# Order of the first loads and projections in an attention layer: K and V ahead of Q, and biases spread by matmuls

## The edit

The loads from GpSimd's queue come in another order, with Wq behind the first parts of Wk and Wv and in three pieces (4096, 2048 and 2048 columns). The first four groups are K's two, V's and then Q's. Q's group runs tile by tile, where the others alternate tiles, waits for each piece, and signals each tile. VectorE marks when the halves of the first pair of heads are there; step 0 waits for that mark and for V's eviction. The biases of K and Q come as one row of 4 KB each; four matmuls with a row of ones spread them over 128 partitions in PSUM, and ScalarE copies them to SBUF. Three of the LANDED steps are smaller.

```diff
@@ -54,9 +54,9 @@
 
 
 
-PRO = [("q", 0, 0), ("v", 0, 0), ("kh", 0, 0), ("kh", 0, 1)]
+PRO = [("kh", 0, 0), ("kh", 0, 1), ("v", 0, 0), ("q", 0, 0)]
 URGENT = [("v", 0, 1), ("kh", 0, 2), ("kh", 0, 3), ("v", 0, 2), ("v", 0, 3)]
-LANDED = {("v", 0, 1): 2, ("kh", 0, 2): 11, ("v", 0, 2): 15, ("v", 0, 3): 20}
+LANDED = {("v", 0, 1): 2, ("kh", 0, 2): 8, ("v", 0, 2): 12, ("v", 0, 3): 15}
 
 WSUM = {("v", 1, 3): ("s", 0, 0), ("q", 2, 1): ("s", 0, 1)}
 ATT = (URGENT + [("q", 0, m) for m in range(1, 4)] + [("k", h, m) for h in range(1, 4) for m in range(4)]
@@ -345,10 +345,11 @@
             return E(nc.semaphore(name))
 
 
-        sW = {k: sem(f"sW{k}") for k in "qo"}
+        sW = {"o": sem("sWo")}
         sWk, sWv = [sem(f"sWk{i}") for i in range(2)], [sem(f"sWv{i}") for i in range(4)]
+        sWq = [sem(f"sWq{i}") for i in range(3)]
         sXT = [sem(f"sXT{i}") for i in range(3)]
-        sBias, sBias2 = sem("sBias"), sem("sBias2")
+        sBias, sBias2, sRow = sem("sBias"), sem("sBias2"), sem("sRow")
         sStg = [sem(f"sStg{i}") for i in range(SR)]
         sQ = [sem(f"sQ{i}") for i in range(QR)]
         sK = [sem(f"sK{i}") for i in range(4)]
@@ -361,13 +362,13 @@
         sX1T = [sem(f"sX1T{i}") for i in range(2)]
 
         pS, pV, pF, pW, pX = sem("pS"), sem("pV"), sem("pF"), sem("pW"), sem("pX")
-        pT = sem("pT")
-
-        aExp, aEv = sem("aExp"), sem("aEv")
+        pT, pB, pQ = sem("pT"), sem("pB"), sem("pQ")
+
+        aExp, aEv, aBias = sem("aExp"), sem("aEv"), sem("aBias")
 
         vInit, vEv, vO, vRec, vMul = sem("vInit"), sem("vEv"), sem("vO"), sem("vRec"), sem("vMul")
         vPrep, vGacc, vX1bf, vLn1, vY = sem("vPrep"), sem("vGacc"), sem("vX1bf"), sem("vLn1"), sem("vY")
-        vMv, vSt, vOwn = sem("vMv"), sem("vSt"), sem("vOwn")
+        vMv, vSt, vOwn, vQ = sem("vMv"), sem("vSt"), sem("vOwn"), sem("vQ")
 
         gInit, gBo, gB2, gVar, gRstd = sem("gInit"), sem("gBo"), sem("gB2"), sem("gVar"), sem("gRstd")
         blk = E(nc.Block())
@@ -392,9 +393,11 @@
 
             e.memset(mhalf[:, :], -0.5).then_inc(gInit, 1)
             load_xt(0)
-            load_cols("q", 0, 8192, sW["q"])
+            load_cols("k", 0, 4096, sWk[0])
             load_cols("v", 0, 2048, sWv[0])
-            load_cols("k", 0, 4096, sWk[0])
+            load_cols("q", 0, 4096, sWq[0])
+            load_cols("q", 4096, 2048, sWq[1])
+            load_cols("q", 6144, 2048, sWq[2])
             load_cols("v", 2048, 2048, sWv[1])
             load_cols("k", 4096, 4096, sWk[1])
             load_cols("v", 4096, 2048, sWv[2])
@@ -472,8 +475,8 @@
 
         @blk.sync
         def _(e):
-            e.dma_start(bk_bc[:, :], AP(bkh, 0, [[0, 128], [1, 1024]])).then_inc(sBias, 16)
-            e.dma_start(bq_bc[:, :], AP(bqh, 0, [[0, 128], [1, 1024]])).then_inc(sBias, 16)
+            e.dma_start(rec[0:1, :], AP(bkh, 0, [[1024, 1], [1, 1024]])).then_inc(sRow, 16)
+            e.dma_start(o_sb[0:1, :], AP(bqh, 0, [[1024, 1], [1, 1024]])).then_inc(sRow, 16)
             e.dma_start(bvc[:, :], bvh.ap()[:, :]).then_inc(sBias, 16)
             e.dma_start(b1c[:, :], b1h.ap()[:, :]).then_inc(sBias, 16)
 
@@ -672,10 +675,8 @@
             def group_inputs(G):
 
                 kind, h, i = GROUPS[G]
-                if kind in "kqv" and i == 0:
+                if kind in "kqv" and i == 0 or G == 0:
                     e.wait_ge(sXT[h % 3], 16 * (h // 3 + 1))
-                if kind == "q" and G == 0:
-                    e.wait_ge(sW["q"], 16)
                 if kind == "kh" and i % 2 == 0:
                     e.wait_ge(sWk[i // 2], 16)
                 if kind == "v" and h == 0:
@@ -765,6 +766,20 @@
                     elif kind == "f2" and kc % 4 == 3:
                         mm.then_inc(pW, 1)
 
+            def first_queries(G):
+
+                group_inputs(G)
+                for tile, out in enumerate(out_banks(G)):
+                    group_wait(G, tile)
+                    for kc in range(8):
+                        if kc == 0:
+                            e.wait_ge(sWq[tile], 16)
+                        if tile == 1 and kc == 4:
+                            e.wait_ge(sWq[2], 16)
+                        st, mv_ = proj_operands(G, tile, kc, 0, 128)
+                        mm = e.matmul(out, st, mv_, start=(kc == 0), stop=(kc == 7))
+                    mm.then_inc(pF if tile else pQ, 1)
+
             def last_group(G):
 
                 order = [(0, 0), (0, 1)] + [x for k in range(6) for x in ((0, k + 2), (1, k))] + [(1, 6), (1, 7)]
@@ -795,8 +810,9 @@
                     e.wait_ge(sQ[p % QR], 32 * (p // QR + (p % QR == 2)))
                 if p % NP == 0 and h >= 1 and r % 16 == 0:
                     e.wait_ge(sK[r // 16], 16 * h)
-                if s in (0, 4):
-                    e.wait_ge(vEv, TAKEN[GIDX["kh", 0, s // 4]] + 2)
+                if s == 0:
+                    e.wait_ge(vEv, TAKEN[GIDX["v", 0, 0]] + 2)
+                    e.wait_ge(vQ, 1)
                 if s == STEPS // 2:
                     e.wait_ge(vEv, TAKEN[GIDX["kh", 0, 3]] + 2)
                 m, fb = key_chunk(p, g)
@@ -841,8 +857,21 @@
                     last.then_inc(pV, 1)
                     done_units[0] += 1
 
-            for G in range(NPRO):
+            def bias_rows():
+
+                e.wait_ge(sRow, 2 * 16)
+                e.wait_ge(vInit, 2)
+                for row, out in ((rec, psO), (o_sb, psF)):
+                    for half in range(2):
+                        mm = e.matmul(out[:, half * 512:half * 512 + 512], ones[0:1, :],
+                                      row[0:1, half * 512:half * 512 + 512], start=True, stop=True)
+                    mm.then_inc(pB, 1)
+                e.wait_ge(aBias, 2)
+
+            bias_rows()
+            for G in range(NPRO - 1):
                 whole_group(G)
+            first_queries(NPRO - 1)
             fill = filler()
             for s in range(TOTAL + DRAIN):
                 if s < TOTAL:
@@ -862,6 +891,9 @@
         def _(e):
             e.wait_ge(vInit, 1)
             e.activation(warm[0:1, 8:16], warm[0:1, 0:8], AF.Exp)
+            for b, (dst, row) in enumerate(((bk_bc, psO), (bq_bc, psF))):
+                e.wait_ge(pB, b + 1)
+                e.activation(dst[:, :], row[:, :], AF.Copy).then_inc(aBias, 1)
             for s in range(TOTAL):
                 if s >= PTR and s % 2 == 0:
                     e.wait_ge(pV, value_count((s - PTR) // STEPS, (s - PTR) % STEPS // 2))
@@ -889,7 +921,7 @@
                 e.wait_ge(vOwn, own[0])
 
             e.memset(warm[0:1, 0:8], 0.0).then_inc(vInit, 1)
-            e.memset(ones[:, :], 1.0)
+            e.memset(ones[:, :], 1.0).then_inc(vInit, 1)
             e.memset(AP(V, 64, [[8192, 128], [128, 64], [1, 64]]), 1.0)
 
             def threshold(G, w):
@@ -906,13 +938,15 @@
 
             def first_queries(G):
 
-                e.wait_ge(pF, G + 1)
                 for tile, ps in enumerate(out_banks(G)):
+                    e.wait_ge(pF if tile else pQ, G + 1 if tile else 1)
                     for p in range(2):
                         lo, at = 64 * p, p * 1024 + tile * 512
                         for half in (0, 64):
                             ins = e.tensor_tensor(Q[half:half + 64, at:at + 512], ps[lo:lo + 64, :],
                                                   bq_bc[lo:lo + 64, tile * 512:tile * 512 + 512], ALU.add)
+                        if tile == 1 and p == 0:
+                            ins.then_inc(vQ, 1)
                     ins.then_inc(vEv, 1)
 
             def evacuate(G):
@@ -921,7 +955,7 @@
                 if kind == "s":
                     threshold(G, i)
                     return
-                if G == 0:
+                if (kind, h, i) == ("q", 0, 0):
                     first_queries(G)
                     return
                 X, Y = out_banks(G)
@@ -1072,7 +1106,8 @@
                 else:
                     divide(p, k - RECS)
 
-            e.wait_ge(sBias, 4 * 16)
+            e.wait_ge(sBias, 2 * 16)
+            e.wait_ge(aBias, 2)
             for G in range(NPRO):
                 evacuate(G)
             for s in range(TOTAL + 2):
```

## The program it belongs to

```python
def _L0_attn_ref(x, Wq, bq, Wk, bk, Wv, bv, Wo, bo):
    scale = 1.0 / jnp.sqrt(jnp.asarray(D, jnp.float32))          # H = 16 heads, D = 1024
    Q = (x @ Wq + bq) * scale
    K = (x @ Wk + bk) * scale
    V = x @ Wv + bv
    Qr = jnp.transpose(Q.reshape(B * H, dk, L), (0, 2, 1))
    Kr = K.reshape(B * H, dk, L)
    w = jax.nn.softmax(jnp.matmul(Qr, Kr), axis=-1)
    Vr = jnp.transpose(V.reshape(B * H, dv, L), (0, 2, 1))
    return jnp.matmul(w, Vr).reshape(B, L, D) @ Wo + bo

def _L0_ffn_ref(x, W1, b1, W2, b2):
    Wq1, Wq2 = _quantize(W1), _quantize(W2)                      # to -1, 0, 1
    h = jax.nn.relu(jnp.einsum('bsd,fd->bsf', x, Wq1) + b1)
    return jnp.einsum('bsf,df->bsd', h, Wq2) + b2

x = L0_attn_x                                                    # (2, 8192, 1024)
x = _layernorm(x + _L0_attn_ref(x, ...))
x = _layernorm(x + _L0_ffn_ref(x, ...))
```

## Where the time went without the edit

| | |
|---|---|
| time, median of 3 runs | 2079.78 us (2077.88 to 2080.49) |
| the profiled execution's own time | 2081.02 us |
| its span, slowest core | 2079.2 us |
| PE busy | 2020.3 us, 97% of the span |
| ACT busy | 1920.0 us, 92% |
| DVE busy | 793.3 us, 38% |
| spans of the 8 cores | 2072.9 to 2079.2 us |

### One profiled run, no edit

The page is one execution under the profiler, slowest core; times in us unless marked ns, Lnnn a source line. Parts: engine busy times, 40 slices in busy tenths (PEclk is TensorE's granted clock), DMA queues, the critical chain, the costliest instruction groups (busy, mean ns, idle before and its releaser), DMA issues.

```text
span 2079.2 us, 43108 instructions; the slowest of 8 cores (2072.9 to 2079.2 us)
## 1 busy us (share of the span) xinstructions
PE 2020.3 (97%) x17976; PEld 1069.5 (51%) x17976; DVE 793.3 (38%) x995; ACT 1920.0 (92%) x2098; POOL 117.7 (6%) x122
## 2 busy tenths in 40 slices
PE   3999999999999999999999999999999999999998
PEld 1556655555545665444455554455456654444443
DVE  2345544455585555422533321223433222224302
ACT  1999999999999999999999999999999999999620
POOL 1000030000020000010210000011200000001200
PEclk9999999999999999999999999999999999999999
DMA  9663473445665446644411113344211113433278
GB/s 163 149 165 113 120 203 120 138 127 143 177 156 162 146 148 203 190 141 112 103 37 57 46 42 97 98 136 120 50 41 47 56 42 97 120 115 98 85 223 255
DMA packets 146513, 251.58 MB, mean 121 GB/s; under 512 B 51344, under 2 KB 54416, under 8 KB 145424
## 3 DMA queue, kind: packets, MB, share of 16 engines
q1 hardware_dynamic: 141280, 227.86, 37.8%
q0 software_dynamic: 5040, 20.97, 5.0%
HBM read 221.79 MB, written 35.39 MB: 124 GB/s over the span
## 4 chain that ended last, share of the span: by engine, by line
PE 75%; ACT 16%; issue 5%; DMA 2%; DVE 1%; POOL 0%; POOLq 0%; DVEq 0%; ACTq 0%; SPq 0%
PE psO L831 32%; PE psF L716 21%; ACT PT L868 16%; PE psS L809 8%; PE psS L805 8%; PE psS L762 3%; PE psF L762 2%; DMA Wk_sb<-Wk 2%; DMA ring<-wq 1%; PE psS L780 0%; DVE rec L1059 0%; DVE stats L979 0%; DVE x L951 0%; DVE A L1065 0%; DVE x L1011 0%
## 5 line engine op out<-in xcount | busy, mean ns | idle before, releaser
L868 ACT ACTIVATE PT<-psS 128x1024 bf16<-128x1024 f32 x2048 | 1895.0, 1038 | 49.1 <-PE psS L809 46.3
L831 PE MATMUL psO<-PT,V 64*128 64x512 bf16 x8192 | 1296.0, 376 | 1.2 <-ACT PT L868 0.9
L805 PE MATMUL psS<-Q,K 64*128 64x512 bf16 x2048 | 770.8, 376 | 13.2 <-ACT PT L868 11.1
L809 PE MATMUL psS<-Q,K 64*128 64x512 bf16 x2048 | 770.5, 376 | 0.0
L831 PEld LDWEIGHTS psO<-PT,V 64*128 64x128 bf16 x8192 | 486.8, 94 | 390.8 <-PE psO L831 18.8
L805 PEld LDWEIGHTS psS<-Q,K 64*128 64x128 bf16 x2048 | 191.2, 93 | 190.4 <-ACT PT L868 85.9
L716 PE MATMUL psF<-x1T,ring 64*128 64x512 bf16 x1536 | 281.9, 376 | 0.2
L716 PE MATMUL psF<-ring,hT 64*128 64x512 bf16 x1536 | 256.1, 376 | 0.5 <-issue 0.5
L809 PEld LDWEIGHTS psS<-Q,K 64*128 64x128 bf16 x2048 | 191.6, 94 | 63.5
L1059 DVE RECIPROCAL rec<-o_sb 64x128 f32<-64x128 f32 x248 | 208.9, 903 | 4.6 <-DVE o_sb L1048 0.5
L954 DVE TENSOR_SCALAR hT<-psF,b1c 128x512 bf16<-128x512 f32 x96 | 67.6, 746 | 298.8 <-PE psF L716 298.8
(11 more groups left out here) (75 smaller groups left out, 790.5 us busy)
## 6 DMA issues: line engine op xcount, KB each, us to landing
ring<-wq SPq DMA_DIRECT2D x200, 512.0 KB, 4.3
Wch<-W SPq DMA_DIRECT2D x128, 512.0 KB, 5.7
wq<-qout SPq DMA_DIRECT2D x64, 256.0 KB, 5.5
x<-x POOLq DMA_DIRECT2D x16, 512.0 KB, 9.4
Q<-qs SPq DMA_DIRECT2D x60, 128.0 KB, 4.5
y<-x SPq DMA_DIRECT2D x14, 512.0 KB, 4.9
xT<-xT POOLq DMA_DIRECT2D x4, 1024.0 KB, 35.3
qs<-stg SPq DMA_DIRECT2D x30, 128.0 KB, 2.5
```

What stands on the lines that cost most here:

```text
L805: mm = e.matmul(psS[:, at:at + 512], K[0:64, k:k + 128], Q[0:64, q:q + 512], start=True, stop=True, tile_position=(0, 0))
L809: e.matmul(psS[:, at + 512:at + 1024], K[64:128, k:k + 128], Q[64:128, q:q + 512], start=True, stop=True, tile_position=(64, 0)).then_inc( ...
L831: return e.matmul(psO[:, half * 512:half * 512 + 512], V[lo:lo + 64, v:v + 128], PT[lo:lo + 64, at:at + 512], start=(g == 0 and first and ...
L868: e.activation(PT[:, (s % PTR) * 1024:(s % PTR) * 1024 + 1024], psS[:, (s % 2) * 1024:(s % 2) * 1024 + 1024], AF.Exp, scale=SOFT_SCALE)._w ...
```

## Forecast, written ahead of the run

The prediction took TensorE, busy 97% of the span once the softmax runs, to set the pace, its work unchanged; the start's 7.5 us gain gave 2079.8 - 7.5 = 2072.3 us, range 2068.5 to 2075.5.

## Timing with the edit

New time over old: 0.9978, so close to no change.

The changed kernel takes 2075.36 us (median of 14 runs) against 2080.07 us before (14 runs): ratio 0.9978, 95% interval 0.9970 to 0.9986, 4.7 us faster. The profiled execution took 2075.87 us; its slowest core is another one than before, core 4.

The account below looks back on a forecast made before the run.

Parts of the forecast that it names:

- The start: Before the first exp: 3 us off from the broadcasts going away, the rest from order; first exp at about 39.2 us, 7.5 earlier.
- The chain inside it: Behind Wq's last quarter: four matmuls, 1.4 us, two of eight query evictions, 1.4 us, and one score pair, 0.4 us.
- VectorE's queue: Before the first exp: VectorE's bias-load wait and eight earlier evictions end at nearly the same time, possibly costing one or two us.
- Every step keeps its pace: From the first exp on, each step takes as long as before, so the 7.5 us gain should reach the end.
- The filler's earlier places: Next K and V groups, placed earlier: they fit the loads by a few us; no loss was counted.
- The other side: Earlier groups meet weights not landed; in-order TensorE stalls some 10 us, giving 2082 us; chance of slower 0.03.

## Looking back

### Why the prediction was nearly right, and the step that failed

**The main cause.** The kernel became 4.7 us faster (2080.07 to 2075.36 us) because the first exp starts 7.55 us earlier (45.70 to 38.15 us on the median core) and the long stretch behind step 64 takes as long as before (1834.8 for 1834.7 us up to step 2047). It did not become 7.5 us faster mainly because in the new order TensorE stands idle for 1.6 to 2.7 us, while VectorE evicts Q, and the granted clock falls to 0.5 for 3.4 to 6.8 us, which makes the first four steps 1.65 us longer. By the ratios of the times the biases alone give the larger part of the gain (0.9985, where the whole change has 0.9978), and the order alone gives none that can be measured (0.9998).

**The start: right in its sum.** The forecast was a first exp 7.5 us earlier: 3 us from the biases' broadcasts, which shared the DMA engines with the input loads, and 4.5 us from running K and V while Wq still lands. Measured were 7.55 us. With the biases changed alone the first exp came 3.3 us earlier and the kernel took 2077.23 us; 4.2 us are left for the order. With the order changed alone the first exp came 5.1 us earlier, so that the two parts do not add up exactly; the times at which loads land differ by one to two us between the cores of one run. The DMA page of the Trainium skill (DMA: Bandwidth & Descriptors, in Queues, rings and completion order) says that each DMA engine takes turns between the queues that have work for it. The trace agrees that the two queues share the engines, though the turns themselves do not show in it: the broadcasts' queue fell from 12.5% to 0.8% of the engines' time, and the last load that the first step needs landed at 34.5 instead of 37.7 us. That the sum came out so close is partly luck: it had been worked out for the slowest core, where the profiled executions differ by 6.8 us (46.69 to 39.90 us).

**The chain inside it: half right.** The forecast had the last quarter of Wq as the last thing to wait for. That was so on two of the eight cores, where it landed at 34.1 and 34.9 us and four matmuls (1.04 us, where 1.4 at the slow clock had been counted) and two evictions followed. On the other six the chain began with Wk's first half at about 19 us, ran without a hole through 56 matmuls and ended in six evictions of Q in a row, at 0.68 us each. The two chains end at similar times (first exp at 37.3 and 38.1 us on the two cores, 37.1 to 39.9 us on the six), and the forecast had named VectorE's queue as a possible loss of one or two us.

**"Every step keeps its pace": the step that failed.** The forecast carried the 7.5 us to the end unchanged. Steps 0 to 4 took 5.45 instead of 3.80 us, which is 1.65 us on the median core and 2.2 us on the slowest. There, on the slowest core, the trace shows TensorE idle from 36.5 to 39.25 us, a granted clock of 0.51 from 39 to 46 us, and eight filler matmuls in 1.92 us instead of 1.15. The section What's actually happening of the Trainium skill's page TensorE: Matmul & The Clock Gate says that the slow state is the default and that activity lifts it. The trace agrees, both at the start, where behind a wait of 9.6 us most matmuls of K's first group took 631 ns each and all of its second group 379 ns, and here. That the idle stretch is what costs was shown by giving TensorE ten more matmuls there: the clock stayed at 1.0 on all cores, steps 0 to 4 took 3.77 us, and the kernel took 2072.97 us, 0.7 us from the 2072.3 that had been forecast for the change. The steps show the cause; how much of the time it is stays uncertain, since the intervals of the two ratios overlap (0.9955 to 0.9980 with the ten matmuls, 0.9970 to 0.9986 without).

The old order did not have this loss, since K's second group ran while VectorE evicted: with the biases changed alone, steps 0 to 4 took 3.77 us. The order taken alone, with the biases still broadcast, was worth nothing that can be measured (2079.82 us, ratio 0.9998, interval 0.9988 to 1.0007), though its first exp came 5.1 us earlier on the median core of the profiled execution. With the ten matmuls added to it the ratio became 0.9990 (0.9980 to 1.0001), so the clock is about 1.7 us of what it lost; what takes the rest is not shown.

**The filler's earlier places: a small loss that was not forecast.** The plan puts four more slots into steps 4 to 12, which took 8.71 instead of 8.04 us. With the old places these steps took 8.06 us again, and 0.22 us were lost behind them; yet the time was 2076.11 us, not lower; a wait of TensorE for a transposing transfer much later had grown from 0.6 to 1.6 us on the slowest core. So putting the places back gains nothing, and a net effect of them is not shown.

**The other side.** The forecast's danger, TensorE stalling on weights that have not landed, did not come: the second half of Wk landed by 44.3 us, and the group that needs it began at 49.9 us on the slowest core, where TensorE waited for no transfer between 39 and 120 us.

### What to carry to other kernels

A start-up that is shortened by reordering has to be read for the holes that it makes on TensorE, and not only for when the last input lands: the last producer ahead of the main loop should be one whose eviction hides behind other matmuls. Where it can't, matmuls that nobody needs can fill the hole: ten of them brought the time from 2075.36 to 2072.97 us here, a gain whose size the intervals leave open. An order with Q's group ahead of another one and Wq still loaded late was not tried. Small tensors that are broadcast by transfers during the first loads take a share of the DMA engines: here two biases made the last load that the first step needs land 2.9 us later. Loaded as one row each and spread by idle engines, they were in place at 11.3 us, long before the first weights at 19.6 us.

### What the runs showed of the hardware that was not expected

The granted clock fell behind idle stretches as short as 1.63 us that followed 16 to 17 us of work. It fell on all eight cores of the changed kernel, and on seven of eight with the order changed alone: one core with a hole of 1.76 us kept its clock, while another with 1.63 us lost it. In both kernels it stayed low for 6.8 us on the two cores with the longest holes (2.73 and 2.74 us), where it fell just before the first scores, and for 3.4 us on the others that lost it. So the time of the slowest core depends on how long its clock stays low: steps 0 to 4 took 5.24 to 5.99 us within one execution of the changed kernel, and 3.76 to 3.77 us where the ten matmuls kept the clock up.
